# First attention with q and k split from the projection's bank, the softmax maxima as one column, and the head loop written out

### Which function is being tuned?

```python
h = tok(x)                                            # [2, 1024, 192]
qkv = einsum('bnd,od->bno', layernorm(h), qkv_w) + qkv_b
q, k, v = heads(split(qkv, 3))                        # 12 heads of 64
scores = einsum('bhnd,bhmd->bhnm', q, k) / sqrt(64.0)
attn = softmax(scores, axis=-1)
out = einsum('bhnm,bhmd->bhnd', attn, v)
h = h + einsum('bnk,ok->bno', merge(out), proj_w) + proj_b
```

### Which lines change?

- ScalarE writes the high part (`HH`, with the bias) straight from the projection's bank, VectorE the low part (`LL`) from the same bank in one operation per half, and the factor 1/8 moves into the exponential. `TQ` and the cast are gone; the bank is free when the low part is done. The A tiles go from slots 0 and 1 to slots 3 and 4.
- The maxima go to `MC` as f32r, one column per block; tile M is a matmul with that column as the weight and an f32r identity, instead of a 128-column bf16 tile `MZ` with a high and a low part. The first M of a unit goes to slot 6.
- The score tiles B of the next unit go from slots 2 to 6 to slots 1 to 6 (`BSLOT`).
- Tile D comes after `pv` of slot 1; the weights of the next pair are split after slot 6 of the pair's second unit.
- The loop over pairs is written out on all engines, with constant waits.
- The six moves are still issued after the last tile C of the unit two before.

```diff
-        BSLOT = [0, 0, 1, 2, 1, 2, 2, 0]
+        BSLOT = [0, 1, 1, 1, 1, 2, 2, 0]
+        def slot_tiles1(u, i):
+            t = [("C", u, i, 0), ("C", u, i, 1)]
+            if i in (3, 4) and u + 2 < UNITS:
+                t += [("A", u + 2, i - 3)]
+            if i in (6, 7) and u + 1 < UNITS:
+                t += [("M", u + 1, i - 6)]
+            if i == 1 and u > 0:
+                t += [("D", u - 1)]
+            return t
...
-            def move(k, nth):
-                sp.wait_ge(ll_done, nth)
+            def move(u):
+                sp.wait_ge(ll_done, ll_number(u, 1))
...
+            for u in range(UNITS):
...
+                sp.wait_ge(rot_ready, tile1[("C", u, KB - 1, 1)] + 1)
+                if u + 2 < UNITS:
+                    move(u + 2)
...
-                nc.scalar.activation(TQ[:, HALF * hh:HALF * hh + HALF], rotT[k % NROT], ACT.Identity,
-                                     scale=qks[:, 0:1], bias=qkbs[:, hcol:hcol + 1]).then_inc(rot_done, 1)
+                nc.scalar.activation(split_of(u)[0][:, HALF * x:HALF * x + HALF], bank1(("A", u, x)), ACT.Identity,
+                                     bias=bias_of(u)).then_inc(hh_done, 1)
...
-                nc.vector.tensor_copy(HH[:, :], TQ[:, :]).then_inc(hh_done, 1)
-                dve.wait_ge(hh_done, u + 1)
-                nc.vector.tensor_tensor(LL[:, :], TQ[:, :], HH[:, :].bitcast(F32), ALU.subtract).then_inc(ll_done, 1)
+                nc.vector.scalar_tensor_tensor(out=low[:, cols], in0=bank1(("A", u, x)), scalar=bias_of(u),
+                                               in1=high[:, cols].bitcast(F32), op0=ALU.add, op1=ALU.subtract)\
+                    .then_inc(ll_done, 1)
...
-                nc.vector.tensor_copy(MZ[:, k % 2, :, MROW], MC[:, k % 2, :]).then_inc(mz_hi, 1)
-                dve.wait_ge(mz_hi, u + 1)
-                nc.vector.tensor_tensor(MZ[:, k % 2, :, MROW + 1], MC[:, k % 2, :], MZ[:, k % 2, :, MROW], ALU.subtract)\
-                    .then_inc(mz_ready, 1)
...
-                    mm = pe.matmul(rotT[k % NROT][:, P * i:P * i + P], MZ[:, j % 2, 4 * hh + i, :], identB[:, :],
-                                   start=True, stop=True)
+                    mm = pe.matmul(bank1(("M", u, x))[0:1, P * i:P * i + P], MC[:, u % 2, 4 * x + i:4 * x + i + 1],
+                                   identR[:, :], start=True, stop=True)
...
+            def b_tile(u, i):
+                if i == 0:
+                    pe.wait_ge(moved_b[u % 2], 64 * (u // 2 + 1))
+                if u > 0 or i >= 2:
+                    pe.wait_ge(rowmax, KB * u + i - 1)
...
+            for u in range(UNITS):
+                nb = 0
+                for i in range(KB):
+                    for k in range(BSLOT[i]):
+                        if u + 1 < UNITS:
+                            b_tile(u + 1, nb)
+                        nb += 1
+                    for x in range(2):
+                        free(("C", u, i, x))
+                        c_tile(u, i, x)
+                    later = slot_tiles1(u, i)[2:]
+                    for kind, *of in later:
+                        if kind != "D":
+                            free((kind, *of))
+                            (a_tile if kind == "A" else m_tile)(*of)
+                    if i > 0:
+                        pv(u, i - 1)
+                    elif u > 0:
+                        pv(u - 1, KB - 1)
+                    for kind, *of in later:
+                        if kind == "D":
+                            free((kind, *of))
+                            den(*of)
```

More of the change, by code:

```diff
@@ L19 @@
 F32R = mybir.dt.float32r
-BF16 = mybir.dt.bfloat16
 I32 = mybir.dt.int32
@@ L39 @@
 MROW = 96
-KC = MROW + 2
 CONV_ROWS = 99
@@ L82, in tower @@
         WP2 = sb("WP2", [MROW, B, 2, C])
-        MZ = sb("MZ", [P, 2, KB, P], BF16)
-        MC = sb("MC", [P, 2, KB])
+        MC = sb("MC", [P, 2, KB], F32R)
         DEN = sb("DEN", [P, HALF])
@@ L99, in tower @@
         gcols = sb("gcols", [P, 3, B, 2, 2])
-        qkb = sb("qkb", [P, 2])
-        qkbs = sb("qkbs", [P, 2])
+        qkb = sb("qkb", [P, 2, 2])
         qks = sb("qks", [P, 1])
@@ L133, in prob2, with bias_of, split_of @@
             return PA[:, at * S:(at + 1) * S]
+        def bias_of(u):
+            return qkb[:, u // 4 % 2, u % 2:u % 2 + 1]
+        def split_of(u):
+            if u == 1:
+                return [PA[:, (2 + i) * S:(3 + i) * S].bitcast(F32R) for i in range(2)]
+            return HH[:, :], LL[:, :]
         def prob(i):
@@ L280, in wait_normed @@
                 eng.wait_ge(norm_act, 2 * (len(done) - of_token))
-        BSLOT = [0, 0, 1, 2, 1, 2, 2, 0]
[L289 to L305, removed]
-            return t
@@ L308, in key_of @@
[L308 to L326, removed]
+        BSLOT = [0, 1, 1, 1, 1, 2, 2, 0]
+        UNITS = 2 * H
+        def slot_tiles1(u, i):
[6 more added lines that the diff above has]
+                t += [("D", u - 1)]
+            return t
@@ new lines, in tower, with bank1, ll_number @@
+        order1 = [("A", u, x) for u in range(2) for x in range(2)] + [("M", 0, x) for x in range(2)] + \
+            [t for u in range(UNITS) for i in range(KB) for t in slot_tiles1(u, i)] + [("D", UNITS - 1)]
+        tile1 = {t: n for n, t in enumerate(order1)}
+        act_freed1 = [sum(t[0] != "A" for t in order1[:n + 1]) for n in range(len(order1))]
+        R1, E1 = len(order1), act_freed1[-1]
+        def bank1(t):
+            return rotT[tile1[t] % NROT]
+        def ll_number(u, x):
+            return 2 * u + x + 1
@@ L349, in tower @@
         tile2 = {t: n for n, t in enumerate(order2)}
-        act_freed = [R1 + sum(t[0] != "A" for t in order2[:n + 1]) for n in range(len(order2))]
+        act_freed = [E1 + sum(t[0] != "A" for t in order2[:n + 1]) for n in range(len(order2))]
         def a_number(q, m):
@@ L379, in _ @@
             sp.dma_start(WRAW[:, :, :, :].rearrange("p a b c -> p (a b c)"), a["w1"][0]).then_inc(raw1, 16)
-            sp.dma_start(qkb[:, :], a["qkb"][0]).then_inc(raw1, 16)
+            sp.dma_start(qkb[:, 0, :], a["qkb"][0]).then_inc(raw1, 16)
             def load_v(b, p):
                 sp.dma_start(V1[:, b, :, :], VD[p, b]).then_inc(v1_in[b], 16)
-            def move(k, nth):
-                sp.wait_ge(ll_done, nth)
[L388 to L391, removed]
+            def move(u):
+                sp.wait_ge(ll_done, ll_number(u, 1))
+                mb, mc = moved_b[u % 2], moved_c[u % 2]
+                high, low = split_of(u)
+                for dst, src, sem_ in [(q_of(u)[0:D1], high[0:D1], mb), (q_of(u)[D1:P], high[0:D1], mb),
+                                       (k_of(u)[0:D1], high[D1:P], mb), (k_of(u)[D1:P], low[D1:P], mb),
+                                       (q2_of(u)[D1:P], low[0:D1], mc), (k2_of(u)[D1:P], high[D1:P], mc)]:
                     sp.dma_start(dst.bitcast(F32), src.bitcast(F32)).then_inc(sem_, 16)
-            move(0, 1)
+            move(0)
             for i in range(4):
@@ L399, in _ @@
             sp.wait_ge(v_ready, 2 * TB)
-            move(1, 2)
+            move(1)
             for i in range(4):
                 sp.wait_ge(v_stored[i], 64)
[L404 to L428, removed]
+            for u in range(UNITS):
+                p, j = u // 4, u % 4
+                if j == 0 and p + 1 < PAIRS:
+                    sp.wait_ge(wl_done, p + 1)
+                    sp.dma_start(WRAW[:, :, :, :].rearrange("p a b c -> p (a b c)"), a["w1"][p + 1]).then_inc(raw1, 16)
+                    sp.dma_start(qkb[:, (p + 1) % 2, :], a["qkb"][p + 1]).then_inc(raw1, 16)
+                sp.wait_ge(rot_ready, tile1[("C", u, KB - 1, 1)] + 1)
+                if u + 2 < UNITS:
+                    move(u + 2)
+                if j == 0:
+                    load_v(1, p)
+                elif j == 2 and p + 1 < PAIRS:
+                    load_v(0, p + 1)
             wait_normed(sp, 1, 3, 3)
@@ L500, in blank @@
             def blank(i):
[L501 to L504, removed]
+                nc.gpsimd.memset(q2_of(i)[0:D1].bitcast(F32), 0.0).then_inc(consts, 1)
+                nc.gpsimd.memset(k2_of(i)[0:D1].bitcast(F32), 0.0).then_inc(consts, 1)
+                pool.wait_ge(consts, 3 * i + 3)
+                nc.gpsimd.memset(k2_of(i)[0:1].bitcast(F32), 1.0).then_inc(consts, 1)
             blank(0)
-            pool.wait_ge(consts, 5)
+            pool.wait_ge(consts, 4)
             def twice(stage, j, g):
@@ L537, in _ @@
             blank(1)
-            pool.wait_ge(consts, 8)
+            pool.wait_ge(consts, 7)
             pool.sem_inc(psum_step, NP)
[L541 to L556, removed]
+            for u in range(UNITS):
+                for i in range(1, KB):
+                    pool.wait_ge(rot_done, act_freed1[tile1[("C", u, i, 1)]])
+                    if i == 1:
+                        if u >= 2:
+                            pool.wait_ge(rot_ready, tile1[("D", u - 2)] + 1)
```

(290 more changed lines are left out.)

89 lines of the change are left out of this document (4 added, 85 removed).

### Where does the old version spend its time?

How to read it: one execution, slowest core, us unless ns; L and a number is a source line. 1 busy time by engine, 2 the same in 40 slices (tenths; PEclk the granted TensorE clock), 3 DMA queues, 4 the chain that set the end, 5 groups by cost and what they waited for, 6 DMA issues and landing times.

```text
span 1438.5 us, 16650 instructions
## 1 busy us (share of the span) xinstructions
PE 1196.2 (83%) x5532; PEld 666.8 (46%) x5532; DVE 915.8 (64%) x1096; ACT 671.1 (47%) x1215; POOL 504.6 (35%) x270
## 2 busy tenths in 40 slices
PE   2648898898989889989999867888888889657899
PEld 1645444444444444444444754333333333116788
DVE  5545778877777878777875747677777777116100
ACT  2423444444435444434444352666777667422333
POOL 2124656647655756655667060000000000001500
PEclk8688999999989999999999966999999999557899
DMA  3243422332224213312330000000000000110000
GB/s 111 69 126 91 99 63 52 77 75 61 58 48 105 58 44 83 85 44 58 71 77 0 1 17 0 1 8 5 4 5 5 5 6 10 62 48 3 20 12 14
DMA packets 33979, 64.15 MB, mean 45 GB/s; under 512 B 5290, under 2 KB 20093, under 8 KB 33693
## 3 DMA queue, kind: packets, MB, share of 16 engines
q1 hardware_dynamic: 21376, 57.08, 15.7%
q10 hardware_dynamic: 12544, 6.29, 1.5%
HBM read 16.03 MB, written 9.58 MB: 18 GB/s over the span
## 4 chain that ended last, share of the span: by engine, by line
PE 60%; DVE 22%; issue 9%; ACT 3%; DMA 3%; SPq 1%; DVEq 0%; POOL 0%; ACTq 0%; POOLq 0%
PE PS L1412 9%; PE PS L1264 8%; PE PS L1223 6%; PE PS L1378 5%; DVE MC L949 5%; PE PS L1208 5%; PE PS L1421 4%; PE PS L1528 4%; PE PS L1306 4%; DVE MZ L955 4%; PE PS L1307 4%; DVE LL L1071 3%; PE PS L1493 2%; PE PS L1351 2%; DVE QK L1061 2%
## 5 line engine op out<-in xcount | busy, mean ns | idle before, releaser
L552 POOL TENSOR_TENSOR PA<-PA 128x1024 f32<-128x1024 f32 x144 | 362.3, 2516 | 91.6 <-ACT PA L708 87.0
L708 ACT ACTIVATE PA<-PS 128x512 f32<-128x512 f32 x384 | 208.8, 594 | 289.3 <-PE PS L1307 285.9
L1071 DVE TENSOR_REDUCE LL<-PS 128x1 fp32r<-128x1024 f32 x192 | 231.6, 1222 | 98.0 <-PE PS L1404 98.0
L949 DVE TENSOR_REDUCE MC<-PS 128x1 f32<-128x1024 f32 x192 | 226.3, 1217 | 99.3 <-PE PS L1223 98.9
L763 ACT ACTIVATE PA<-PS 128x512 f32<-128x512 f32 x384 | 202.4, 600 | 89.6 <-PE PS L1412 89.0
L1264 PE MATMUL PS<-PA,V 128*64 128x512 f32 x768 | 212.8, 634 | 0.0
L1412 PE MATMUL PS<-QK 64*128 64x512 f32 x384 | 156.2, 490 | 44.5 <-DVE QK L1061 41.5
L1306 PE MATMUL PS<-QK 128*128 128x512 f32 x384 | 159.5, 415 | 2.1 <-ACT QK L681 2.1
L1404 PE MATMUL PS<-QK 64*128 64x512 f32 x384 | 154.9, 479 | 6.4 <-DVE LL L1071 5.9
L1223 PE MATMUL PS<-QK 128*128 128x512 f32 x380 | 123.4, 436 | 41.8 <-DVE MC L949 41.8
L1307 PE MATMUL PS<-QK 98*128 98x512 f32 x384 | 156.7, 408 | 0.0
(11 more groups left out here) (173 smaller groups left out, 1581.3 us busy)
## 6 DMA issues: line engine op xcount, KB each, us to landing
QK<-HH SPq DMA_DIRECT2D x96, 256.0 KB, 4.8
QK<-LL SPq DMA_DIRECT2D x48, 256.0 KB, 4.6
VD<-BIG ACTq DMA_DIRECT2D x16, 384.0 KB, 3.0
V<-VD SPq DMA_DIRECT2D x12, 512.0 KB, 4.9
OD<-BIG SPq DMA_DIRECT2D x48, 34.0 KB
WRAW<-in_w SPq DMA_DIRECT2D x6, 256.0 KB, 3.8
out<-HT SPq DMA_DIRECT2D x16, 96.0 KB, 1.6
WP<-in_wp SPq DMA_DIRECT2D x1, 1152.0 KB, 7.3
```

The source lines that it names most:

```text
L552: nc.gpsimd.tensor_tensor(psum_of(j), prob(i), psum_of(j), ALU.add).then_inc(psum_step, 1)
L708: nc.scalar.activation(prob(i)[:, HALF * x:HALF * x + HALF], rotT[k % NROT], ACT.Exp)\
L949: nc.vector.tensor_reduce(MC[:, k % 2, i:i + 1], scoreB[i % 2], AX.XY, ALU.max, negate=True)\
L1071: nc.vector.tensor_reduce(MZ2[:, i, at:at + 1], scoreB[head], AX.XY, ALU.max, negate=True).then_inc(rowmax, 1)
```

### How long did it take before?

| | us |
|---|---|
| median of 3 runs | 1439.37 |
| profiled execution, own time | 1440.32 |
| its span | 1438.5 |
| PE busy | 1196.2 (83%) |
| VectorE (DVE) busy | 915.8 (64%) |
| ScalarE (ACT) busy | 671.1 (47%) |
| GpSimd (POOL) busy | 504.6 (35%) |
| tile B's reductions, L949, 192 of them | 226.3 |
| the subtraction for `LL`, L938, 24 of them | 75.1 |

### What was expected?

PE sets the pace in the first attention: 24.6 + 0.5 + 3.0 + 1.0 = 29.1 us a unit against 28.0, about 24 us more over 22 units, some 8 us given back: 1455 us, between 1412 and 1482 us.

### What happened to the run time?

New time over old: 1.0317, so slower.

| | before | after |
|---|---|---|
| median, us | 1438.16 | 1483.09 |
| runs, us | 1433.92 to 1440.01 | 1475.33 to 1490.81 |
| profiled execution, own time, us | 1440.32 | 1490.81 |
| its span, us | 1438.5 | 1489.0 |
| VectorE busy, us | 915.8 | 854.6 |

The kernel before was timed once more beside it, hence the slightly other median. The change made the kernel slower: ratio 1.0317, 95% interval 1.0245 to 1.0388, or 45 us. VectorE has 61 us less to do and the kernel is slower all the same, so something new costs more than the removed work gave back.

A forecast was written before the change was run, and what follows sets the result against it.

The forecast's parts named there:

- A new wait for the moves outweighs the removed work: First attention, each unit: PE reaches tile B before the fourth move lands at 6.8 us; slower overall, chance 0.64.
- PE work of a unit, 24.6 us plus 0.5 us for the f32r turn: First attention: PE work per unit without the old waits, 24.6 us, plus perhaps 0.5 us for turning the maxima.
- The wait, about 3.0 us: At tile B in slot 1: PE has about 3.8 us of work before moves land at 6.8 us, so stands 3.0 us.
- The clock: PE's work behind the new wait in each unit: slower clock there, allowed 1 us.
- The mean unit of before, 28.0 us: First attention before the change: units of 26.9 us, every fourth 31.4 us, a mean of 28.0 us.
- Prologue and fewer cold stretches give back some 8 us: Prologue without cast, subtraction and one wait for moves, plus fewer cold stretches than before: some 8 us gained.
- The other side: Moves land 1.5 us earlier against PE's order, clock holds: unit 26.6 us, kernel about 1403 us; chance of faster 0.3.

### Why the prediction had the direction right and the size too small

The forecast was 1455 us, between 1412 and 1482 us; measured were 1483.09 us, just above that range and 45 us above the kernel before, where 16 us were forecast.

The main cause of the measured slowdown: the change puts the first score tile of a unit one slot earlier, where the moves of q and k have not landed. PE stands 3.4 us there in every unit, and its clock falls to the lower level (1.2 GHz) meanwhile. Putting the score tiles back to the slots of before, the first in slot 2, with all else of the change kept, took the kernel from 1483.09 to 1366.67 us, below the 1438 us of before. That one list costs 116 us; the rest of the change, without it, gains 70.

- **A new wait for the moves outweighs the removed work: right.** The forecast put the landing of the fourth move 6.8 us after the first issue; in the trace PE starts on its tile after 6.76 us. Two small errors cancel in that: the fourth move is issued 1.8 us after the first, not 2.2, and takes 4.9 us to land, not 4.6.
- **PE work of a unit, 24.6 us plus 0.5 us for the f32r turn: right in the sum.** With the tile back in slot 2, where PE waits 0.4 us for the moves in 500 us, a unit takes 25.13 us. No run shows the two terms apart.
- **The wait, about 3.0 us: right in its cost, slightly short in the trace.** PE stands 3.4 us, since it is done with its work 3.3 us after the issue, not 3.8: the tile that turns the maxima, counted at up to 0.6 us, had begun before the issue (416.85 against 417.05 us) and holds PE for only 0.1 us more. By the unit's length the wait costs 3.0 us (28.14 us with the wait filled, 25.13 us without it).
- **The clock, "I allow 1 us for the slower clock behind it": the step that failed.** It costs 2.6 us. With the wait filled by 13 matmuls whose result is overwritten, PE stood only 0.34 us, the moves landed as before, and a unit took 28.14 us instead of 30.74. In the changed kernel the granted clock is 0.50 from 423.8 to 428 us and 0.62 from 428 to 430 us, through tile B, C, `pv` and most of D, so nearly a whole slot of work runs at half speed. Missed by 1.6 us in each of 22 units, that is about 35 us. With the two sizes given below, 35 - 9 + 2 makes up the 28 us between forecast and measurement.
- **The mean unit of before, 28.0 us: 0.4 us low.** From 172.46 to 740.67 us, 20 units, it is 28.4 us, because some of the units counted at 26.9 us take 28.4 us or more, partly at the lower clock. That makes about 9 us the other way.
- **"Prologue and fewer cold stretches give back some 8 us": in part right.** The first moves of the loop of units come 5.6 us earlier than before (140.24 against 145.84 us), which leaves some 2 us of the 8 missing. Stretches at the lower clock became more, not fewer (mean granted clock 0.89 against 0.97). The stretch from the last unit's moves to the end is 5.4 us longer (703.2 against 697.8 us): it holds the last of the 22 waits, 3.48 us, with the granted clock at 0.50 behind it.
- **The other side, moves that land 1.5 us earlier and a clock that holds, for about 1403 us (its own terms give about 1401): a real mechanism, not this kernel's case.** When each move brought half the bytes, the wait fell to 0.79 us, the clock held, and the kernel took 1382.5 us; whole moves land when forecast.

The Trainium skill, page "TensorE: Matmul & The Clock Gate", section "HAM oscillation — how this bites in real kernels", describes a kernel that waits for a DMA in every tile and therefore begins every tile at the lower clock. This trace agrees: a wait of about 3.5 us in each unit, the granted clock 0.50 behind it, 1.00 when the wait is filled.

One thing this does not settle: how much of the 70 us that the rest of the change gains belongs to the split from the bank, to the maxima's column, to the written-out loop and to the earlier weights. The trace shows their waits gone; none was run alone.

### What carries over to other kernels?

When operations in front of a DMA-fed tile are removed or moved away, work out again when the engine reaches that tile: the transfer is triggered by the same event as before, and what hid it has gone. The Trainium skill, page "DMA: Bandwidth & Descriptors", section "Rules for kernel authors", says to issue early and to wait late; here "late" was one slot, 3 us of PE work, worth 116 us over 22 units. And price a wait of PE together with the work behind it at the lower clock: here 3.0 us of waiting brought 2.6 us of slow matmuls with it.

### What did the runs show of the hardware?

- **PE can gain time by doing useless work.** Thirteen matmuls whose result is overwritten, put into each wait for the moves, made the changed kernel 50 us faster (1483.1 to 1433.1 us); the mean granted clock went from 0.89 to 1.00 over 200 to 700 us, and the moves landed no earlier.
- **VectorE operations took several times as long beside GpSimd's additions.** In the kernel before the two multiplications that write the outputs (64x512, both inputs in SBUF) lie where GpSimd is mostly idle, and take 690 ns in the median; after the change they lie beside its additions and take 1868 ns. The split of the weights (128x512) went from 694 to 2757 ns a piece. The Trainium skill, page "SBUF — State Buffer", section "Who interferes with whom", says that a VectorE instruction with two SBUF inputs contends with a GpSimd instruction that reads SBUF; the trace agrees. The new low part, which reads one input from PSUM, takes 750 ns beside the same additions; the old subtraction of the whole 1024 columns, with both inputs in SBUF, took 3301 ns in the mean beside them and 1.23 us in the two units before they begin.
- **A tiny operation can hold a whole chain.** The cast of 128x8 maxima took 2297 ns in the mean before the change, the subtraction of the same size behind it 195 ns; PE stood for 0.51 us of it in each unit. The first such cast, before GpSimd's additions begin, took 187 ns.
